# Axis stages of a state-space kernel: scaled triangles on ScalarE and wide products on VectorE and GpSimd

**Trace summary.** How to read it: one execution, slowest core, us unless ns; L and a number is a source line. 1 busy time by engine, 2 the same in 40 slices (tenths; PEclk the granted TensorE clock), 3 DMA queues, 4 the chain that set the end, 5 groups by cost and what they waited for, 6 DMA issues and landing times. The chain is left out here.

```text
span 19112.1 us, 290534 instructions
## 1 busy us (share of the span) xinstructions
PE 16120.1 (84%) x60280; PEld 8249.4 (43%) x60280; DVE 17478.0 (91%) x48304; ACT 13984.3 (73%) x18454; POOL 15672.6 (82%) x10820
## 2 busy tenths in 40 slices
PE   5786888888888888888688888888888888887666
PEld 2333444444444444444344444444444444442222
DVE  3888999999999999999899999999999999996666
ACT  4665777777777777777577777777777777772566
POOL 2665888888888889888699999999999999984555
PEclk8998999999999999999899999999999999998888
DMA  1001000000000000000000000000000000000000
GB/s 33 14 13 14 11 11 10 10 10 11 11 11 11 11 11 11 11 11 11 12 11 11 11 11 11 11 11 11 11 11 11 11 11 11 11 9 22 11 11 10
DMA packets 778298, 228.57 MB, mean 12 GB/s; under 512 B 747760, under 2 KB 750476, under 8 KB 776332
## 3 DMA queue, kind: packets, MB, share of 16 engines
q1 hardware_dynamic: 776332, 206.79, 8.3%
HBM read 143.66 MB, written 62.97 MB: 11 GB/s over the span
## 5 line engine op out<-in xcount | busy, mean ns | idle before, releaser
L1238 POOL TENSOR_TENSOR h_sm<-h_sm,h_wr 128x768 f32<-128x768 f32 x2944 | 5399.7, 1834 | 695.6 <-DVE h_wr L1018 610.2
L1238 POOL TENSOR_TENSOR w_sm<-w_sm,w_wr 128x768 f32<-128x768 f32 x2944 | 5398.5, 1834 | 502.5 <-DVE w_wr L1018 405.0
L1402 PE MATMUL w_pz<-w_xr,w_tri 128*128 128x384 f32 x9984 | 4461.3, 530 | 787.3 <-DVE w_wr L1018 620.9
L1402 PE MATMUL h_pz<-h_xr,h_tri 128*128 128x384 f32 x9984 | 4436.6, 527 | 767.6 <-DVE h_wr L1018 603.5
L1018 DVE SCALAR_TENSOR_TENSOR h_wr<-h_pz,h_bct,h_rbuf 128x192 f32<-128x192 f32 x11776 | 4253.3, 408 | 181.3 <-PE h_pz L1402 180.8
L1018 DVE SCALAR_TENSOR_TENSOR w_wr<-w_pz,w_bct,w_rbuf 128x192 f32<-128x192 f32 x11776 | 4242.2, 408 | 99.2 <-PE w_pz L1402 98.7
L992 DVE SCALAR_TENSOR_TENSOR h_xr<-h_cbuf,h_bct,h_pdx 128x192 f32<-128x192 f32 x9984 | 3635.8, 405 | 73.5 <-issue 32.9
L992 DVE SCALAR_TENSOR_TENSOR w_xr<-w_cbuf,w_bct,w_pdx 128x192 f32<-128x192 f32 x9984 | 3634.5, 405 | 74.1 <-issue 33.1
L1114 ACT ACTIVATE h_cbuf<-h_pe_e,h_consts 128x1024 f32<-128x1024 f32 x2304 | 2525.7, 1112 | 1541.6 <-PE h_pe_e L1390 1341.2
L1114 ACT ACTIVATE w_cbuf<-w_pe_e,w_consts 128x1024 f32<-128x1024 f32 x2304 | 2526.4, 1112 | 1493.9 <-PE w_pe_e L1390 1295.8
L1137 ACT ACTIVATE w_rbuf<-w_pe_e,w_consts 128x1024 f32<-128x1024 f32 x2304 | 2476.3, 1113 | 0.0
(11 more groups left out here) (362 smaller groups left out, 20130.6 us busy)
## 6 DMA issues: line engine op xcount, KB each, us to landing
h_lt<-pieces_s SPq DMA_DIRECT2D x512, 96.0 KB, 4.4
w_lt<-pieces_s SPq DMA_DIRECT2D x512, 96.0 KB, 4.3
pieces_s<-h_pieces SPq DMA_DIRECT2D x384, 48.0 KB, 2.1
pieces_s<-w_pieces SPq DMA_DIRECT2D x384, 48.0 KB, 2.1
h_xt<-first_s SPq DMA_DIRECT2D x34, 128.0 KB, 5.5
w_xt<-first_s SPq DMA_DIRECT2D x34, 128.0 KB, 3.1
m_u<-hn_s SPq DMA_DIRECT2D x32, 128.8 KB, 2.7
m_u<-slots_s SPq DMA_DIRECT2D x32, 128.8 KB, 2.6
```

What stands on the lines that cost most here:

```text
L1238: tt(sm[:, g], sm[:, g], wr[:, u % 3], ALU.add).then_inc(s_add, 1)
L1402: t.matmul(pz[:, P % 2, 0:2 * DX], tri[:], x, start=True, stop=True).then_inc(s_z, 1)
```

**Timings so far.**

| what | value |
|---|---|
| time, median of 3 runs | 19100.8 us (19094.44 to 19101.3) |
| profiled execution, its own time | 19113.85 us |
| span of its profile | 19112.1 us |
| busy: PE, DVE, ACT, POOL | 16120.1, 17478.0, 13984.3, 15672.6 us (84%, 91%, 73%, 82%) |
| first axis stage, first load to first `fill` | 1543.0 to 1665.8 us |
| its 64 tiles, first to last `fill` | 1665.8 to 9391.8 us, 120.7 us a tile |
| from 5000 to 9000 us: busy PE, DVE, ACT, POOL | 3553.6, 3865.5, 3125.0, 3593.8 of 4000 us |
| two records of `sums` (L1402), 128x384, in a row | 0.81 to 0.91 us |

**Reference program.**

```python
def selective_scan(u, delta, A, B, C, D):
    A = jnp.clip(A, -5.0, 5.0)
    dA = jnp.einsum('bld,dn->bldn', delta, A)
    dB_u = jnp.einsum('bld,bld,bln->bldn', delta, u, B)
    ...
    c = jnp.exp(jnp.minimum(c, 15.0))      # c: suffix sums of dA along l
    c = jnp.flip(c, axis=1)
    x = jnp.cumsum(dB_u * c, axis=1) / (c + 1e-06)
    y = jnp.einsum('bldn,bln->bld', x, C)
    return y + u * D
```

**Change tried.** Of 96 pairs, 42 (`SCALED`: the 18 of `OTHER` and 24 more, `WIDE`) now get B through the triangle: ScalarE scales the triangular matrix by B, once for each state, into a ring of six pairs (`tb`), and TensorE multiplies each state by its own scaled triangle. c * dx of both states is then one product of 128x384, on VectorE for `WIDE`, on GpSimd for `OTHER`. `scale_c` goes. Three buffers are shared with others. In the preparation the weights are loaded from two queues, the 16 products that make `decay` are divided among VectorE (7), GpSimd (3) and ScalarE (6) and stand beside the front of the first tile, and the first input is loaded earlier.

```diff
         OTHER = [P for P in range(PAIRS) if P % 8 == 7 or P % 16 == 11]
+        WIDE = [P for P in range(PAIRS) if P % 8 in (1, 5)]
+        SCALED = sorted(OTHER + WIDE)
+        NS2, RING = len(SCALED), 6
...
 def product(T, par, P, bc_done):          # VectorE
...
+                    if P in WIDE:
+                        v.tensor_tensor(xr[:, P % 3, :].rearrange("p (m d) -> p m d", m=2),
+                                        cbuf[:, ch % 2, n % 16:n % 16 + 2, :],
+                                        pdx[:, g * DX:(g + 1) * DX].unsqueeze(1).broadcast_to([128, 2, DX]),
+                                        ALU.mult).then_inc(s_x, 1)
+                        return
...
-                def scale_c(T, q, ch, bc_done):
...
+                def triangles(T, q, ch, part, bc_done, start=False):
+
+                    mine = [P for P in SCALED if P // 8 == ch]
+                    if part == 0 and bc_done is not None:
+                        act.wait_ge(s_fe, bc_done)
+                    for P in mine[part:] if part == len(CUTS) - 1 else mine[part:part + 1]:
+                        g, n, i = P // 48, (P % 48) * 2, SCALED.index(P)
+                        if not start or i >= RING:
+                            act.wait_ge(s_z, T * PAIRS + (SCALED[i - RING] + 1 if i >= RING else
+                                                          SCALED[i - RING] + 1 - PAIRS))
                         for m in range(2):
+                            ins = a.activation(tb[:, i % RING, m, :], tri[:], ACT.Copy,
                                                scale=bct[:, q, g * 2 * NX + n + m:g * 2 * NX + n + m + 1])
+                        ins.then_inc(s_tb, 1)
...
                         for j in range(2):
                             c_group(TT, nx, j, free and j == 0)
-                        for j in range(2):
-                            r_group(TT, nx, j, free and j == 0)
+                        triangles(TT, slot, nx, 0, ready, fresh)
+                        r_group(TT, nx, 0, free)
+                        triangles(TT, slot, nx, 1, None, fresh)
+                        r_group(TT, nx, 1, False)
...
+                        triangles(TT, slot, nx, 2, None, fresh)
                         c_group(TT, nx, 2, False)
                         r_group(TT, nx, 2, False)
-                        if ch == 11:
-                            scale_c(F, q, 0, base + BC_AT + 1)
-                        else:
-                            scale_c(T, par, nx, None)
...
 def product(T, P):                        # GpSimd
-                    pool.wait_ge(s_cb, T * len(OTHER) + OTHER.index(P) + 1)
+                    pool.wait_ge(s_c, T * GRP + 3 * ch + 3)
...
 def sums(T, P):                           # TensorE
-                    t.matmul(pz[:, P % 2, 0:2 * DX], tri[:], x, start=True, stop=True).then_inc(s_z, 1)
+                    if P in SCALED:
+                        for m in range(2):
+                            mm = t.matmul(pz[:, P % 2, m * DX:(m + 1) * DX], tb[:, i % RING, m, :],
+                                          x[:, m * DX:(m + 1) * DX], start=True, stop=True)
+                        mm.then_inc(s_z, 1)
+                    else:
+                        t.matmul(pz[:, P % 2, 0:2 * DX], tri[:], x, start=True, stop=True).then_inc(s_z, 1)
...
-                for d in range(16):
-                    last = v.tensor_scalar(decay[:, :, :, d], asel.rearrange("p (m n) -> p m n", n=NX), low4[:, d:d + 1],
-                                           None, ALU.mult)
...
+                for d in range(3):
+                    make_decay(d)
```

More of the change, by code:

```diff
@@ L744, in phase_axis @@
         rl = sb("rl", [128, JB * TB])
-        dt = sb("dt", [128, JB * TB])
+        dt = rl
         dx = sb("dx", [128, JB, TB])
@@ L748, in phase_axis @@
         sf = sb("sf", [128, JB * TB])
-        sfx = sb("sfx", [128, JB * TB])
-        rest = sb("rest", [128, JB * TB])
+        sfx = ab
+        rest = sf
         pieces = sb("pieces", [128, 3, JB * TB], BF16)
@@ L758, in phase_axis @@
         sm = sb("sm", [128, 2, 4, DX])
+        tb = sb("tb", [128, 6, 2, TB])
         yb = sb("yb", [128, JB, 2, 64])
-        yz = sb("yz", [128, JB, TB])
+        yz = th[:].rearrange("p (j t) -> p j t", j=JB)
         to = sb("to", [128, TB])
@@ L769, in phase_axis @@
         s_go, s_xt, s_pd = sem(tag + "prepared"), sem(tag + "input"), sem(tag + "pieces_stored")
+        s_pad, s_clip, s_asel, s_dec = (sem(tag + n) for n in ("input_cleared", "a_clipped", "a_pieces", "decay_made"))
         s_lt = [sem(tag + "pieces_loaded0"), sem(tag + "pieces_loaded1")]
@@ L777, in phase_axis @@
         s_r0, s_res = sem(tag + "residual_step"), sem(tag + "residual")
-        s_cb, s_xo, s_dxs = sem(tag + "c_times_b"), sem(tag + "other_products"), sem(tag + "dx_copied")
+        s_tb, s_xo, s_dxs = sem(tag + "scaled_triangle"), sem(tag + "other_products"), sem(tag + "dx_copied")
         PAIRS, GRP, UN = 96, 36, 24
@@ L808, in bodies @@
             yield NT2 - 1, 1, 0, False, True
+        CUTS = (0, 1, 2)
         raw = cbuf[:].rearrange("p a n d -> p (a n d)")
@@ L836, in _ @@
                 ld(ident[:], ident_in)
[L837 to L840, removed]
                 for i in range(8):
@@ L845, in _ @@
                     q = slice(64 * g, 64 * g + 64)
[L846 to L849, removed]
                     ld(cols[q], w["cols"].rearrange("(j d) n -> d j n", j=JB))
@@ L869, in load_x @@
                         sp.dma_start(dst, src).then_inc(s_xt, 16)
+                sp.wait_ge(s_pad, 1)
+                load_x(place(0), 0)
                 sp.wait_ge(s_go, 1)
-                load_x(place(0), 0)
                 with sp.Fori(0, NT2 // 8) as m:
@@ L900, in step @@
                     dve.wait_ge(s_prep, k[0])
-                for big in (inw, inz, wdt, wbc, wo, xt):
+                v.memset(xt[:], 0.0).then_inc(s_pad, 1)
+                for big in (inw, inz, wdt, wbc, wo):
                     v.memset(big[:], 0.0)
@@ L908, in _ @@
                 dve.wait_ge(s_w, 16 * NW)
+                v.tensor_scalar(am, am, -5.0, 5.0, ALU.max, ALU.min).then_inc(s_clip, 1)
                 v.tensor_copy(ones[:], ident[0:JB, 0:JB].unsqueeze(2).broadcast_to([JB, JB, TB]))
@@ L942, in _, with a_pieces, make_decay @@
                 step(v.tensor_tensor(bsc[:, 1:2], bn[:, 1:2], bsc[:, 2:3], ALU.subtract))
[L944 to L954, removed]
-                for d in range(16):
-                    last = v.tensor_scalar(decay[:, :, :, d], asel.rearrange("p (m n) -> p m n", n=NX), low4[:, d:d + 1],
-                                           None, ALU.mult)
-                step(last)
                 for m, (s, n) in enumerate([(s_r, 2), (s_wd, 2), (s_add, UN), (s_res, 1), (s_e, 2 * GRP), (s_go, 1)]):
                     v.memset(mark[:, m:m + 1], 0.0).then_inc(s, n)
+                def a_pieces():
+                    dve.wait_ge(s_aexp, 2)
+                    step(v.tensor_scalar(am, am, 5.0, None, ALU.min))
+                    step(v.tensor_copy(around, am))
+                    v.tensor_scalar(asel, around, pick[:, 0:1], None, ALU.mult)
+                    step(v.tensor_tensor(arest, am, around, ALU.subtract))
+                    step(v.tensor_copy(around, arest))
+                    v.scalar_tensor_tensor(asel, around, pick[:, 1:2], asel, ALU.mult, ALU.add)
+                    step(v.tensor_tensor(arest, arest, around, ALU.subtract))
+                    step(v.tensor_copy(around, arest))
+                    v.scalar_tensor_tensor(asel, around, pick[:, 2:3], asel, ALU.mult, ALU.add).then_inc(s_asel, 1)
+                    dve.wait_ge(s_asel, 1)
+                def make_decay(d):
+                    return v.tensor_scalar(decay[:, :, :, d], asel.rearrange("p (m n) -> p m n", n=NX),
+                                           low4[:, d:d + 1], None, ALU.mult)
                 def make_xc(F, q):
@@ L976, in gated @@
                     dve.wait_ge(s_ff, f + 1)
-                    v.tensor_tensor(yz[:].rearrange("p j t -> p (j t)"), pf[:, 0:JB * TB], gate[:, q],
+                    v.tensor_tensor(th[:], pf[:, 0:JB * TB], gate[:, q],
                                     ALU.mult).then_inc(s_fe, 1)
@@ L1022, in weighted @@
                     ins.then_inc(s_wd, 1)
+                a_pieces()
                 make_xc(0, 0)
+                for d in range(3):
+                    make_decay(d)
                 prefix(0)
+                for d in range(3, 7):
+                    last = make_decay(d)
+                last.then_inc(s_dec, 1)
                 make_gate(0, 0)
@@ L1054, in _, with ld @@
                 a = nc.scalar
+                def ld(dst, src):
+                    act.dma_start(dst, src).then_inc(s_w, 16)
+                ld(inT, w["inT"])
+                ld(upT, w["upT"])
+                ld(dtT, w["dtT"])
+                ld(taps, w["taps"].rearrange("k (j d) -> k j d", j=JB).partition_broadcast(128))
```

(47 more changed lines are left out.)

**Effect.** New time over old: 0.9981, so close to no change.

The changed kernel takes 19063.8 us (median of 16 runs, 19053.46 to 19079.84), the kernel before 19101.1 us (16 runs, 19094.44 to 19114.65): a ratio of 0.9981, 95% interval 0.9973 to 0.9988. That is 37 us less, where 331 were forecast. The profiled execution has a span of 19066.6 us.

What follows compares the result with a forecast made beforehand. VectorE was taken to set the pace in the two axis stages, about 120.7 us a tile. Sum: 19101 - 520 + 256 - 70 = 18767; predicted 18770 us, between 18540 and 18970.

Steps and rivals of the forecast that it cites:

- 520 us saved by 3072 wide products: Axis stages, 24 pairs a tile: one tensor_tensor of 128x384 replaces two scalar_tensor_tensor of 128x192 on VectorE, about 520 us less.
- 256 of them lost again to a late ScalarE: Around chunks 5 and 6, with the table loads: triangles before ratio groups cost VectorE some 2 us a tile, 256 us.
- 70 saved in the preparation: Decay products spread over three engines beside the front, weights on two queues: about 35 us a stage, 70 in all.
- The saving of one wide product: VectorE, unbroken stretch: next instruction starts 0.47 us after a 128x384 tensor_tensor, 0.64 after the old pair, 0.17 us less.
- All of it on the path: Both axis stages: VectorE sets the pace almost without a gap, so the whole 520 us saving counts as time.
- The late ScalarE: Chunks 5 and 6: TensorE already waited 1.35 us for a ratio group; VectorE would lose some 2 us a tile.
- The price of one triangle: ScalarE, 84 instructions of 128x128 a tile: estimated 0.30 us each, 25 us a tile, against 14 us of scalings dropped.
- TensorE's divided products: TensorE: four records of 192 columns with own weights take 0.81 us, as two of 384 do; nothing counted.

**Why the prediction was wrong.**

The forecast was 19101 - 520 + 256 - 70 = 18767 us: 520 us saved by 3072 wide products on VectorE, 256 of them lost again to a late ScalarE, 70 saved in the preparation. The kernel took 19063.8 us, 37 us less than before.

**Main cause.** The gain of the wide products was eaten in the main by the ScalarE work that pays for them. With the triangles not made (B left out of those pairs, so that there are no scalings either) and all else as changed, the kernel took 18731.9 us: making them costs 332 us. That term of the forecast, 256 us, named the right mechanism and the right place, chunks 5 and 6 of twelve counted from 0, and was too small.

**The step that put the time outside the range** was another: that all of the 520 us lie on the path. With 332 in place of 256 the sum would be 18843 us, inside the range of 18540 to 18970. About 260 us more of the saving never reached the time, triangles or not.

**The saving of one wide product was right.** 0.17 us was forecast; in the changed kernel the next instruction starts 0.46 us after it, against 0.65 after the pair that it replaces, and chunks in which VectorE never waits became 0.37 us shorter, two wide products each. At 0.18 us that is 553 us in 3072 products.

**"All of it on the path" was wrong.** The tiles, which should have become 553 us shorter, became 39 us longer: 592 us were lost, not 256. The 332 us of the triangles explain more than half. The other 260 us are lost with no triangles too. There chunks 5, 7, 8 and 10 gain 0.36 to 0.37 us, but in the first stage the others gain less, so that a tile stays some 2.3 us behind twelve times 0.36 (means of 48 tiles):

- Chunks 1 to 4 make 0.9 us of it. Chunks 1 and 2 gain 0.18 us each (9.82 to 9.64, 10.06 to 9.88), chunk 3 nothing (11.61 to 11.63). In chunk 3 TensorE makes the projections of the next tile between the sums; VectorE already waited 1.46 us for sums there before the change, and still waits 1.48.
- Chunk 9 makes 0.5 us: it became longer (9.10 to 9.26), because two of its sums wait for GpSimd's products. In 7000 us TensorE waits 78.7 us for these, and before the change in no line.
- Chunks 11 and 0, around the start of a tile, make 0.6 us. VectorE's waits for nothing but issue take 87 us in 7000 there, 32 before. What they come from is open.
- Chunk 6 makes 0.3 us. The scan that VectorE makes there takes 1.38 us by the median, 0.95 before.

This is read from the two traces; no run took any of the four away, and none had neither triangles nor divided products. The average of 91% busy hid that the limit changes from chunk to chunk.

**The late ScalarE was sized by one wait, where it is a whole stretch.** The forecast took the 1.35 us for which TensorE had waited on a ratio group, added the triangles in front of that group, and came to 2 us a tile. A bound on what it costs is the time that ScalarE needs, almost without a pause, from the first c group of chunk 6 to the third of chunk 7, with the log and its two table loads in between: from 6079.77 to 6096.87 us before, 17.10 us with 0.22 of waits; from 6058.76 to 6079.22 us after, 20.46 us with 0.33 of waits. The difference of 3.4 us is seven pairs of triangles at 0.59 us less one pair of scalings at 0.7. VectorE cannot start pair 56, the first of chunk 7, before that third group: before the change it started 0.83 us behind the group, in the changed kernel 0.11 us. It did not wait for the group even then, in 63 of the first stage's 64 tiles. In chunk 5 it did wait for a c group, 0.89 us a tile, and started 0.03 us behind it. In chunk 6 it waited 1.5 us a tile for sums, which TensorE made late and at half its clock because the ratio group was late; and coming late, its scan fell beside an addition of GpSimd and took 1.78 us by the median. These ended within 0.1 us of ScalarE's own bound. In chunks 5 and 6 together VectorE lost 2.3 us, and 0.7 us of saving that it would have had there: 3.0 us a tile. That 22% of ScalarE's time was idle on average (before the change, from 5000 to 9000 us: 3125.0 busy of 4000) said nothing of this stretch, where it was idle for 1%.

**The price of one triangle was right.** 0.30 us was forecast, 0.29 measured (a pair of them 0.58 to 0.59 from start to start). The Trainium skill, "ScalarE: Activation LUTs", "What ACT_TABLE_LOAD costs", gives 186 ns + 0.833 ns for each element, 93 ns for a pointer operand, and an overlap of 93 ns, so an estimate of 0.39 us for one triangle and 0.29 us for its distance to the next: this trace agrees, with 397 ns and 0.29 us.

**Changing the order of the work gave little back.** The forecast had put the loss down to the triangles that stand before the ratio groups. With the two ratio groups of the worst pass moved ahead of the triangles the kernel took 19034.9 us, and with all triangles of two passes moved behind the groups 19002.3 us: 29 and 62 of 332 us. In the second of these runs chunk 5 was as short as with no triangles (8.73 us), but the ratio group for which TensorE waits in chunk 6 came only 0.4 us sooner, as triangles still stood before it, and chunk 6 took 13.08 us in place of 12.56. The third c group there came 1.9 us sooner and pair 56 started 1.1 us behind it; late sums, at half the clock again, and the scan held VectorE. So the amount of work is the better account, but an order that also spares TensorE's wait was not tried.

**The clock was not forecast, and alone it was not the cause either.** TensorE stood 2.21 us in chunk 6 and then ran at a granted clock of 0.50 for about 3 us. With ten products put into that wait the clock stayed at 1.00, and the kernel took 19034.5 us, 29 us less; the chunk took 12.47 in place of 12.56 us. VectorE's scan, which came sooner, waited the longer for GpSimd's addition (1.83 us in place of 1.22), and ScalarE's third c group, ending 0.11 us before pair 56, would have allowed hardly more. What the fall costs where neither of these stands behind it was not measured.

**TensorE's divided products cost nothing, as forecast.** Four records of 192 columns, each with its own weights, took 0.82 us in a row, like two of 384. With the products in one piece again, and the triangles still made, the kernel took 19122.8 us, no faster. (The 59 us more stand in one chunk of the second stage; their cause is open.)

**The preparation was right.** 70 us were forecast; with the preparation alone changed the kernel took 19025.2 us, 75 us less than before. It is larger than the whole measured gain of 37 us: without it the change would have been a loss of some 39 us.

**What to carry to other kernels.**

Before work is moved to an engine with idle time, look for the longest stretch in which that engine never pauses and ask what waits for its end: added work beyond the slack behind that stretch is paid, whatever the average says. Price a saving chunk by chunk as well, by which wait ends last there; a faster instruction is worth little or nothing where its engine already waits for another. When three waits lie behind one another, taking one away shows the next, so only a run that takes the work itself away sizes the cause. An instruction that starts just after another's end need not have waited for it: compare the distance with that of one that did wait (0.11 and 0.03 us here).

**What the hardware showed that was not expected.**

A scan on VectorE, with both inputs in SBUF, did not run beside an addition of GpSimd. Before the change it took 0.95 us by the median of the first stage (0.94 to 2.44); in one tile looked at closely it began 0.12 us before the end of a product of GpSimd. In the changed kernel it began during an instruction of GpSimd in 63 of the first stage's 64 tiles and ended 0.81 to 0.82 us after the end of that instruction in all of them, and so it did in the runs with the ratio groups first and with the wait filled: it took 2.42 us when it began 0.22 us into an addition of 1.82 us, 1.22 us when it began 1.41 us into it. This agrees with the Trainium skill, "SBUF — State Buffer", "Who interferes with whom": a VectorE instruction with two SBUF inputs contends with a GpSimd instruction that reads SBUF, and the ports that the two share are an exclusive lock. VectorE's other products here take one input from PSUM; they ran beside the same additions at their usual 0.65 us a pair. The profile shows such a wait as a longer instruction, not as idle time, so a table of waits leaves it out.

TensorE's granted clock fell to half after it had stood 2.21 us (and 2.59 us in the run with the triangles behind the groups), and did not after 1.35 us (before the change) or 1.64 us (ratio groups first), in a stretch that was otherwise busy.
